# Routing on PSUM operands, spread over the shared phase, with the opening loads in smaller parts

**Profiler page.** How to read it: one execution, slowest core, us unless ns; L and a number is a source line. 1 busy time by engine, 2 the same in 40 slices (tenths; PEclk the granted TensorE clock), 3 DMA queues, 4 the chain that set the end, 5 groups by cost and what they waited for, 6 DMA issues and landing times.

```text
span 386.1 us, 9436 instructions
## 1 busy us (share of the span) xinstructions
PE 363.6 (94%) x2286; PEld 317.2 (82%) x2289; DVE 300.9 (78%) x615; ACT 243.0 (63%) x583; POOL 250.6 (65%) x949
## 2 busy tenths in 40 slices
PE   7799988999999999999999899999889998999984
PEld 3476655777999999999999899999657776999964
DVE  3789899776888888878999867777867777888853
ACT  4677656554555555566666555555764857999952
POOL 1459675620587778686989866866557641789860
PEclk9799999999999999999999999999989999999999
DMA  7906998667478787878999967571170065889805
GB/s 250 410 30 191 425 426 374 258 228 304 146 253 335 271 329 276 323 233 294 288 292 275 276 247 267 222 278 50 25 290 2 2 249 245 326 366 372 329 2 217
DMA packets 17765, 96.30 MB, mean 249 GB/s; under 512 B 5186, under 2 KB 5738, under 8 KB 12906
## 3 DMA queue, kind: packets, MB, share of 16 engines
q1 hardware_dynamic: 17738, 95.98, 66.8%
HBM read 62.36 MB, written 15.47 MB: 202 GB/s over the span
## 4 chain that ended last, share of the span: by engine, by line
PE 39%; DVE 16%; issue 11%; ACT 11%; DMA 9%; POOL 8%; POOLq 3%; SPq 1%; DVEq 1%; ACTq 0%
PE ps L1202 33%; DVE ps L906 8%; ACT hidden_hi L590 6%; POOL residual L533 6%; DMA expert_weights<-expert_weights_split 5%; DMA expert_weights_split<-expert_weights 3%; PE ps L1380 2%; ACT w_bot L654 2%; DVE ps L891 2%; DVE hidden_lo L910 2%; ACT gelu_out L585 1%; POOLq L525 1%; DMA b<-in_b_layer 1%; PE ps L1209 1%; POOL expert_weights L451 1%
## 5 line engine op out<-in xcount | busy, mean ns | idle before, releaser
L1202 PE MATMUL ps<-tile_x,expert_weights 128*128 128x384 f32 x672 | 138.1, 340 | 1.5 <-DMA expert_weights<-expert_weights_split 1.2
L1202 PEld LDWEIGHTS ps<-tile_x,expert_weights 128*128 128x128 f32 x672 | 115.2, 188 | 8.1 <-issue 1.5
L475 POOL TENSOR_TENSOR residual<-residual,tile_out 128x32 f32 x336 | 77.3, 268 | 41.1 <-DVE tile_out L916 41.1
L590 ACT CAST hidden_hi<-ps 128x384 fp32r<-128x384 f32 x112 | 53.9, 481 | 75.7 <-DVE ps L906 74.1
L910 DVE TENSOR_TENSOR hidden_lo<-ps,hidden_hi 128x384 fp32r<-128x384 f32 x112 | 62.5, 558 | 30.5 <-ACT hidden_hi L590 27.8
L465 POOL CAST tile_x<-x_hi_lo 128x64 fp32r x336 | 65.6, 246 | 21.5 <-issue 21.0
L1202 PE MATMUL ps<-hidden_hi,expert_weights 128*128 128x384 f32 x224 | 75.5, 337 | 1.0 <-DVE hidden_lo L910 1.0
L906 DVE TENSOR_TENSOR ps<-gelu_out,ps 128x384 f32<-128x384 f32 x112 | 62.1, 554 | 3.2 <-ACT gelu_out L585 2.9
L1202 PE MATMUL ps<-x_hi_lo,shared_weights 128*128 128x512 f32 (+1 forms) x192 | 55.6, 419 | 7.4 <-DVE hidden_lo L895 5.6
L585 ACT ACTIVATE gelu_out<-ps 128x384 f32<-128x384 f32 x112 | 55.7, 498 | 3.0 <-PE ps L1202 3.0
L1202 PEld LDWEIGHTS ps<-x_hi_lo,shared_weights 128*128 128x128 f32 x192 | 36.2, 194 | 21.3 <-DVE hidden_lo L895 10.3
(11 more groups left out here) (163 smaller groups left out, 536.1 us busy)
## 6 DMA issues: line engine op xcount, KB each, us to landing
expert_weights<-expert_weights_split SPq DMA_DIRECT2D x28, 1536.0 KB, 6.7
tile_weights<-w_hi_lo SPq DMA_DIRECT2D x23, 770.5 KB, 3.8
expert_weights_split<-expert_weights SPq DMA_DIRECT2D x8, 1536.0 KB, 10.6
weight_stage<-in_w_layer SPq DMA_DIRECT2D x8, 768.0 KB, 8.3
w_hi_lo<-in_w_layer SPq DMA_DIRECT2D x8, 384.0 KB, 7.0
x_raw<-in_x_feature SPq DMA_DIRECT2D x4, 512.0 KB, 6.3
x_slots<-in_x_feature SPq DMA_DIRECT2D x1, 2048.0 KB, 7.8
out<-out_rows SPq DMA_DIRECT2D x8, 256.0 KB, 2.7
```

Of the source, the lines that this page charges most:

```text
L475: last = pool.tensor_tensor(row, row, zs[:, par, q, :], ALU.add)
L590: act.copy(hh[:, c, 0:NT], bank(2 * c + 1, NT)).then_inc(f_hi, 1)
L1202: last = pe.matmul(out, w[a], m[b], start=start and n == 0, stop=stop and n == 2)
```

**Old kernel.**

| | us |
|---|---|
| median of 3 runs (387.05 to 389.08) | 388.42 |
| the profiled execution, its time | 387.85 |
| its span | 386.1 |
| PE busy in the span | 363.6 (94%) |
| DVE busy | 300.9 (78%) |
| ACT busy | 243.0 (63%) |
| POOL busy | 250.6 (65%) |

**Computes.**

```python
rw = softmax(router_logits)            # 128 batches, 8 experts
w, sel = top_k(rw, 2); w = w / w.sum()
dense_w = zeros(B, E).at[arange(B)[:, None], sel].add(w)
out = sum_e dense_w[:, e] * gemma_mlp(x, skill_gate[e], skill_up[e], skill_down[e])
out = out + gemma_mlp(x, shared_gate, shared_up, shared_down)   # gelu(x Wg) * (x Wu), then Wd
...
# layers 1 to 3: adapters mixed by cond_8, weights mixed by cond_8, and one of 8 experts by argmax
```

**Patch.** The routing's operands move, most of them from SBUF to PSUM (banks 6 and 7); the chain of partial sums over experts becomes one product with a triangle of ones and one reduction; the steps stand at units 1 to 31 in place of 3 to 23. The load of cond comes first, the shared gate and up weights come in two halves and the first x in single groups, the constants come later; the rounding of the constants to bf16 goes from VectorE to GpSimd. The splits of the experts' weights and of x are interleaved on GpSimd and begin one unit earlier on ScalarE. The matmuls that find slots move one group later, and three idle matmuls at the start go. The diff, cut (declarations, semaphores, and the rest of the renamed operands are left out):

```diff
+
+LOADC = 5
 CREDIT = 2
...
+        def half_of(w, half):
+            return w.rearrange("p (w n) -> p w n", w=2)[:, :, half * I0 // 2:(half + 1) * I0 // 2]
+
+
+        def x_at(n):
+            return [(n + 7) // 4] if n % 4 == 1 and (n + 7) // 4 < NG else []
+
+        def thirds_at(n):
+            return [third for third in range(3 * E) if 2 + 11 * third // 12 == n]
...
-            nb = B // LOADC
-            sp.dma_start(stage[:, 0, 0:2 * I0], w0_d[E, :, 0:2 * I0]).then_inc(ld_gu, 16)
-            sp.dma_start(xraw[:, 0:nb, :], xt_d[:, 0:nb, :]).then_inc(ld_x[0], 16)
+            def shared_gate_up(half):
+                sp.dma_start(half_of(stage[:, 0, 0:2 * I0], half), half_of(w0_d[E, :, 0:2 * I0], half)).then_inc(ld_gu[half], 16)
+
+            def x_groups(load, a, b):
+                sp.dma_start(xraw[:, a * G:b * G, :], xt_d[:, a * G:b * G, :]).then_inc(ld_x[load], 16)
+
+
+            sp.dma_start(cond[:, :], cond_d).then_inc(ld_cond, 16)
+            shared_gate_up(0)
+            x_groups(0, 0, 1)
+            shared_gate_up(1)
+            x_groups(1, 1, 2)
+            sp.dma_start(stage[:, 0, 2 * I0:], w0_d[E, :, 2 * I0:]).then_inc(ld_w[0], 16)
             sp.dma_start(kc[:, :], consts_d).then_inc(ld_c, 16)
-            sp.dma_start(cond[:, :], cond_d).then_inc(ld_c, 16)
-            sp.dma_start(stage[:, 0, 2 * I0:], w0_d[E, :, 2 * I0:]).then_inc(ld_w[0], 16)
-            sp.dma_start(b1[:, :], b1_d).then_inc(ld_c, 16)
-            sp.dma_start(b2[:, :], b2_d).then_inc(ld_c, 16)
-            for i in range(1, LOADC):
-                sp.dma_start(xraw[:, i * nb:(i + 1) * nb, :], xt_d[:, i * nb:(i + 1) * nb, :]).then_inc(ld_x[i], 16)
+            x_groups(2, 2, 4)
...
                 if e == 2:
-                    sp.wait_ge(ws_lo, 2)
+                    sp.wait_ge(ws_lo, 3)
...
-            for e in range(STAGES):
-                stage_expert(e)
+            stage_expert(0)
+            stage_expert(1)
+            x_groups(3, 4, 6)
+            x_groups(4, 6, 8)
+            stage_expert(2)
...
-            sp.wait_ge(experts_known, 2)
+            sp.wait_ge(experts_known, 1)
...
-            for g in range(2, NG):
+            pool.wait_ge(ld_c, 16)
+            pool.tensor_copy(kb[:, :], kc[:, 0:4 * P]).then_inc(kb_done, 1)
+
+            def x_lo_part(g):
...
-            for e in range(E):
-                for part in range(6):
-                    if part % 2 == 0:
-                        pool.wait_ge(wx_hi, 3 * e + part // 2 + 1)
+            def expert_lo(e, third):
+                pool.wait_ge(wx_hi, 3 * e + third + 1)
+                for part in (2 * third, 2 * third + 1):
                     a, b = part * W0 // 6, (part + 1) * W0 // 6
                     pool.tensor_tensor(wx[:, e % BUFS, 1, a:b], stage[:, (e + 1) % STAGES, a:b], wx[:, e % BUFS, 0, a:b].bitcast(F32),
                                        ALU.subtract).then_inc(wx_lo, 1)
-            pool.wait_ge(tables, 3)
+
+            x_lo_part(1)
+            for n in range(VS):
+                for g in x_at(n):
+                    x_lo_part(g)
+                for third in thirds_at(n):
+                    expert_lo(third // 3, third % 3)
+            pool.wait_ge(tables, 1)
...
-            act.wait_ge(ld_gu, 16)
-            act.copy(ws[:, 0, 0:2 * I0], stage[:, 0, 0:2 * I0]).then_inc(ws_hi, 1)
+            def shared_hi(half):
+                act.wait_ge(ld_gu[half], 16)
+                act.copy(half_of(ws[:, 0, 0:2 * I0], half), half_of(stage[:, 0, 0:2 * I0], half)).then_inc(ws_hi, 1)
 
             def x_hi_part(g):
-                act.wait_ge(ld_x[g * LOADC // NG], 16)
+                act.wait_ge(ld_x[g if g < 2 else 1 + g // 2], 16)
                 act.copy(xt[:, g * G:(g + 1) * G, 0, :], xraw[:, g * G:(g + 1) * G, :]).then_inc(x_hi, 1)
 
+            shared_hi(0)
             x_hi_part(0)
-            x_hi_part(1)
-            act.wait_ge(ld_w[0], 16)
...
             act.wait_ge(max_done, 1)
             act.activation(rt[:, 0, :], cond[:, :], ACT.Exp, bias=sc[:, 1:2]).then_inc(exp_done, 1)
-
-            act.activation(sc[:, 7:8], kc[:, 0:1], ACT.Gelu_apprx_tanh)
-
+            act.activation(sc[:, 7:8], cond[:, 0:1], ACT.Gelu_apprx_tanh)
+            shared_hi(1)
...
             gelu(0, 0)
-            x_hi_part(2)
+            act.wait_ge(ld_w[0], 16)
+            act.copy(ws[:, 0, 2 * I0:], stage[:, 0, 2 * I0:]).then_inc(ws_hi, 1)
+            x_hi_part(1)
             for n in range(VS):
                 hi(n, n % 2)
                 if n + 1 < VS:
                     gelu(n + 1, (n + 1) % 2)
                 else:
                     gelu_tile(VS, 0)
-                if n + 3 < NG:
-                    x_hi_part(n + 3)
-                for third in range(3 * E):
-                    if n == 3 + 5 * third // 6:
-                        expert_hi(third // 3, third % 3)
+                for g in x_at(n):
+                    x_hi_part(g)
+                for third in thirds_at(n):
+                    expert_hi(third // 3, third % 3)
...
-            def shared_lo(n, a, b):
-                dve.wait_ge(ws_hi, n + 1)
-                dve.tensor_tensor(ws[:, 1, a:b], stage[:, 0, a:b], ws[:, 0, a:b].bitcast(F32), ALU.subtract).then_inc(ws_lo, 1)
-
-            shared_lo(0, 0, 2 * I0)
-            for g in range(2):
-                dve.wait_ge(x_hi, g + 1)
-                dve.tensor_tensor(xt[:, g * G:(g + 1) * G, 1, :], xraw[:, g * G:(g + 1) * G, :],
-                                  xt[:, g * G:(g + 1) * G, 0, :].bitcast(F32), ALU.subtract).then_inc(x_lo, 1)
-
-            dve.wait_ge(ld_c, 16 * 4)
...
+            for e in range(E - 1):
+                dve.memset(desc[:, e:e + 1], float(E - e))
+            step(dve.memset(desc[:, E - 1:], 1.0))
+
+            def shared_lo(half):
+                dve.wait_ge(ws_hi, half + 1)
+                dve.tensor_tensor(half_of(ws[:, 1, 0:2 * I0], half), half_of(stage[:, 0, 0:2 * I0], half),
+                                  half_of(ws[:, 0, 0:2 * I0], half).bitcast(F32), ALU.subtract).then_inc(ws_lo, 1)
+
...
-            step(dve.tensor_copy(kb[:, :], kc[:, 0:4 * P]))
-
...
+
+            shared_lo(0)
+            dve.wait_ge(x_hi, 1)
+            dve.tensor_tensor(xt[:, 0:G, 1, :], xraw[:, 0:G, :], xt[:, 0:G, 0, :].bitcast(F32), ALU.subtract).then_inc(x_lo, 1)
...
             dve.tensor_copy(pair[:, E:2 * E], oh[:, 0, :]).then_inc(pair_done, 1)
-            dve.memset(scan[:, :, :, 0:E], 0.0).then_inc(pair_done, 1)
-            shared_lo(1, 2 * I0, W0)
...
+            shared_lo(1)
...
+            def scratch(a, *shape):
+                v = ps[:, 6, N0 + a:N0 + a + math.prod(shape)]
+                return v if len(shape) == 1 else v.rearrange("p (a b) -> p a b", b=shape[1])
+
+            count = ps[:, 7, 2 * E:4 * E].rearrange("p (l e) -> p l e", l=2)
+            rank = ps[:, 7, 0:2 * E].rearrange("p (l e) -> p l e", l=2)
+            iota_ps = ps[:, 6, 0:N0]
+            full, place, weight = scratch(0, 2, E), scratch(2 * E, 2, E), scratch(4 * E, E)
+            rw = scratch(5 * E, 2)
+            prod = scratch(6 * E, 3, E)
+            end, slot = ends[:, 0, :, :], ends[:, 1, :, :]
+
+            tile_end = ps[0:1, 6, N0 + 5 * E:N0 + 5 * E + 40]
+            weighted = ps[:, 7, 64:64 + N0]
...
+            def route_iota():
+                dve.wait_ge(ld_c, 16)
+                step(dve.tensor_copy(iota_ps, iota))
 
             def route_counts():
 
                 dve.wait_ge(rank_done, 1)
-                step(dve.tensor_copy(rc[:, :], bank(7, 4 * E)))
+                step(dve.tensor_scalar(up4[:, :], count[:, 1, :], float(TB3 - 1), None, ALU.add))
+
+            def route_compared():
                 step(dve.tensor_tensor(cmp_t[:, :, 0:CEIL], count[:, 0, :].unsqueeze(2).to_broadcast([P, E, CEIL]),
                                        kc[:, None, C_FULL:C_FULL + CEIL].to_broadcast([P, E, CEIL]), ALU.is_ge))
-                step(dve.tensor_scalar(up4[:, :], count[:, 1, :], float(TB3 - 1), None, ALU.add))
...
             def route_ends():
-
-                a, b = scan[:, 0, :, :], scan[:, 1, :, :]
-                dve.wait_ge(pair_done, 3)
-                step(dve.tensor_copy(a[:, :, E:], full))
-                step(dve.tensor_tensor(b[:, :, E:], a[:, :, E:], a[:, :, E - 1:2 * E - 1], ALU.add))
-
-            def route_lists():
-                a, b = scan[:, 0, :, :], scan[:, 1, :, :]
-                step(dve.tensor_tensor(a[:, :, E:], b[:, :, E:], b[:, :, E - 2:2 * E - 2], ALU.add))
-                step(dve.tensor_tensor(b[:, :, E:], a[:, :, E:], a[:, :, E - 4:2 * E - 4], ALU.add))
+                step(dve.tensor_tensor(upto[:, :, :, :], full.unsqueeze(2).to_broadcast([P, 2, E, E]),
+                                       kc[:, None, C_UPTO:C_UPTO + E * E].rearrange("p l (e f) -> p l e f", f=E).to_broadcast([P, 2, E, E]),
+                                       ALU.mult))
```

(153 more changed lines are left out.)

19 lines of the change are left out of this document (7 added, 12 removed).

**Outcome.** The edit saved 2.9% of the run time.

| | before | after |
|---|---|---|
| median, first series (4 and 4 executions) | 387.83 us | 378.83 us (374.08 to 380.52) |
| ratio, 95% interval | | 0.9707 (0.9635 to 0.9778) |
| profiled execution: time, span | 387.85, 386.1 us | 380.52, 378.4 us |
| start of the first down product | 16.58 us | 12.78 us |
| start of the first routed tile | 91.04 us | 77.75 us |

The ratio leaves out the two longest executions of after, and the profiled one is the longest of all (380.52 us), so its trace can show a delay that the shorter ones have less of.

A forecast was written before the change was run, and what follows sets the result against it. It took the shared phase to be held by TensorE's waits for VectorE's remainder, lengthened by routing steps. From 388.4 us it took 5.4 (shared phase) and 2.5 (opening): 380.5 us, 8 times in 10 between 374.5 and 385.5.

The forecast's parts named there:

- The opening: Before the shared units: gets shorter as first weights are split in halves and cond comes first; 2.5 us gained.
- The low clock of the first stretch: First ten us of the shared phase (clock 0.72 granted): about 2.8 of the 13.6 us too many.
- The gaps in which TensorE waits for VectorE's remainder: Shared phase: most of the remaining 10.8 us too many; half of that, 5.4 us, expected back.
- The half: Shared phase: share of the remaining 10.8 us expected back from fewer routing steps and operands out of SBUF, 5.4 us.
- the 10.8 us: Shared phase: what remains of 13.6 us over the 62.3 us for 270 well-fed matmuls, after 2.8 us for low clock.
- a step of VectorE is long when GpSimd works on SBUF: Routing steps in the shared phase: same 128x8 product takes 159 or 649 ns, by whether GpSimd works on SBUF then.
- The danger: Shared phase: ScalarE waits in order for experts' stores, so denser units could stall, giving all back with 3 us more, 391 us.
- The routed tiles: After the shared phase: bound by TensorE, they and the later layers should only shift.

**Why the prediction was right in its direction and near in its time, and wrong in several of its steps.**

The main cause of the measured gain is that TensorE no longer waits in the shared phase. The first routed tile starts at 77.75 us and not 91.04, 13.3 us earlier: 3.8 us from the opening (first down product at 12.78 us, before 16.58), 2.1 us of low clock that are gone, and 7.4 us of gaps and their restarts. The last part needs two things at once: with the whole old routing put back alone, the phase from the first down product to the first routed tile took 72.0 us and not 65.0; with the old order of splits and loads put back alone, 69.6 us.

- The opening was to give 2.5 us, through parts that come and are split sooner. It gave 3.8 us up to the first down product, about 0.7 us of it because the three matmuls ahead of that product no longer run at half the clock (1.45 us before, about 0.7 after by the pace of those behind them). So about 3.1 us stand against the 2.5: the size was too small. No run put the opening back alone, so what made it shorter is argued; with the old order of splits and loads put back, 1.4 us of it went again.
- The low clock of the first stretch (0.72 from 10 to 20 us) was counted as a loss of 2.8 us that stays. Its size was right (2.1 us and the 0.7 of the opening), but it went, and this step failed: from the first down product on the clock is 1.00 in both traces of after. Before, TensorE stood idle for 1.43, 0.72 and 0.65 us between 11 and 15 us, and from 15 to 21 us its clock was 0.50; after, the first two of these shrank to 1.24 and 0.16 us and the third was gone. The 2.1 us are the two units (nine matmuls each) from 16.58 us on, 3.84 and 2.48 us against 2.12 us for a unit later.
- The gaps in which TensorE waits for VectorE's remainder, reckoned at 10.8 us, were to come back by half, 5.4 us. All of them went: before, 5.6 us in 10 waits, 0.65 us of it in the opening, and after, none. With the restarts this is 7.4 us; at 28.91 us of before, a gap of 0.21 us stretched the six matmuls around it from 1.43 to 1.90 us. Two terms were mis-sized here. The half was too small, since the routing's steps now fit the slack beside ScalarE's copy completely. And the 10.8 us were too large: they rest on 62.3 us for 270 matmuls, but after, TensorE takes 65.0 us from the first down product to the first routed tile without a pause (278 matmuls), so beside the low clock there were 7.4 us to gain.
- That a step of VectorE is long when GpSimd works on SBUF was right in the main, and it is one of several reasons. With the operands put back in SBUF alone VectorE was busy 60.5 us and not 54.3, an operation of 128x8 took 645 ns and ended with GpSimd's series, and the phase took 67.5 us. "SBUF: two separate sides" in the Trainium skill's page SBUF — State Buffer says that an instruction of VectorE with two SBUF inputs and one of GpSimd that reads SBUF need a shared pair of ports, which the one that starts first holds for its whole length while the other is blocked; the trace agrees, 645 ns with both inputs in SBUF against 175 ns with one of them in PSUM. A working GpSimd alone does not decide it: before, products of 159 and 649 ns lie in one series of GpSimd, the short one started where two of its instructions meet (34.23 us), the long one within an instruction and until its end (35.07 us).
- The place of the operands alone is 2.5 us of the 7.0 that the routing is worth; putting the short steps back on their old units alone costs 1.1 us (66.1). The other 3.4 us no run puts down to one thing: they lie with the number of steps, or with several of these together.
- The order of the splits was left out of the sum, and the stores of the split experts' weights to HBM were named only as a danger. This step failed. Once the routing is short, the stores are the next limit: with the old order of splits and loads ScalarE waited 7.1 us for them, the phase took 69.6 us and the first routed tile started at 83.80 us. The danger was real; what kept it off is the new order, by which the first store is issued at 20.20 us, against 32.00 before and 28.12 with the old order put back.
- The routed tiles were to shift unchanged. This step failed in some executions. In the first trace TensorE waited 5.6 us for expert loads there, before 1.2 us, with loads landing up to 13.6 us after issue; in a second trace of the same kernel it waited 0.2 us. With the six loads of the layer-2 weight stack moved away from the expert loads, these landed after 6.4 us in the median and 6.7 at most, and none was waited for.

So 380.5 us came within 1.7 us of the median of the first four executions (378.83) by luck, through errors of opposite sign: 13.3 us gained where 7.9 were forecast, and up to 5.4 us lost again where none was. In four further executions the median was 374.97 us. Why the stack loads cost more in one execution than in the next was not settled. That the change itself makes them worse is not shown either: before had waits of 1.2 us there, from one trace.

**What to carry to other kernels.**

When a small chain of operations shares an engine with a pipeline, ask whether each piece fits the slack of one unit; pieces over it cost a gap and a restart each. Here keeping operands out of SBUF was worth 2.5 us, spreading the short steps 1.1, and the whole routing 7.0. Before counting on such a gain, look for the next limit behind the one removed, here stores that ScalarE waits for in order, and start that work earlier in the same change. Compare two executions before explaining a loss in a stretch that the change did not touch. And where the profile names an engine as the one waited for, ask whether what it finished is needed there: here GpSimd's copies ended last, but for the next tile.

**What the runs showed of the hardware that was not expected.**

A loss of clock followed a wait: 4.1 us of TensorE waiting for a tile's weights were followed by 3 us at a granted 0.50, so the wait cost more than itself. With the stack loads moved, a wait of 2.2 us was followed by 0.50 from 264 to 270 us. A wait of 1.2 us that ended at 188.43 us in the first trace of after was not (1.00 from 188 to 191 us).

With six loads of 128 to 384 KB, each to 8 to 24 partitions, among them on the same queue, loads of 1,536 KB landed after up to 13.6 us in one trace and 9.4 in another; without them they took 6.2 to 6.7 us.

The first 12 shared matmuls took 3.08 us in one execution and 4.89 us in another of the same kernel, although the profile's rows give a clock of 1.00 for both:

```profile
6.57 3.08 PE L1249 MATMUL ps<-x_hi_lo,shared_weights 128*128 128x512 f32 x12 [1.25 <-issue]
```

```profile
6.62 4.89 PE L1249 MATMUL ps<-x_hi_lo,shared_weights 128*128 128x512 f32 x12 [0.88 <-issue]
```

The first entry of the clock in the trace lies at 4.8 us in the first of these and at 10.7 us in the second; a 1.00 ahead of it is no reading. So it is in all eight traces: where the first entry lies ahead of these matmuls (4.4 to 7.5 us) they took 3.08 or 3.09 us, where it lies after their start (10.0 to 10.7 us) 4.44 to 4.89 us. The latter seem to have begun at the lower of TensorE's two levels; no entry shows it. The first down product started at 12.78 and 12.93 us all the same, since in the first execution TensorE waited 1.24 us in between.
